# The first feed-forward, dealt out over the attention passes of the next batch

### What does this kernel compute?

```python
# layer 0
x = x + tanh(g_xattn[0]) * xattn0(layernorm(x), ctx_2048)   # 16 heads of 16, 1024 tokens against 2048 keys
#   out = softmax(q k^T) v, with q, k, v and the probabilities rounded to 8-bit steps; out @ Wp + bp
x = x + tanh(g_ffn[0]) * ffn0(layernorm(x))
#   w1, w3, w2 rounded to {-s, 0, s}; g = silu(x w1^T) * (x w3^T); g w2^T; 682 hidden features
# layer 1: a second cross-attention (16 heads of 128, 512 keys to a batch), then a feed-forward in block-scaled numbers
```

### What does the change do?

The feed-forward stage is gone. The work of batch b (transposes, projection, layer norms, hidden blocks, contraction) is cut into 38 slots that begin at pass 34 + 32 b, so that batches 0, 1 and the greater part of 2 fall into the 128 attention passes, and the end of 2 and nearly all of 3 into the key stage, at two slots for each of its 16 steps, with eight slots behind it. On TensorE a slot's work stands between the two halves of the scores. The loops of the attention are unrolled. ScalarE copies h3 out of PSUM beside its Tanh, and GpSimd multiplies by that copy, where VectorE did it. The projection's bias is added to x once at the start by GpSimd. The rounding of w1, w3, w2 moves into passes 4 to 28. The feed-forward's buffers get room of their own.

```diff
--- before.py
+++ after.py
@@ sync: when the last weights are loaded
-            sp.wait_ge(c_y, 2 * NB)
+            sp.wait_ge(ct_y, NB)
@@ gpsimd
+            po.tensor_tensor(bp0, bp0, st[:, 4:5].to_broadcast([P, D]), op=ALU.mult).then_inc(x_gb, 1)
+            po.wait_ge(x_gb, 1)
+            po.tensor_tensor(x, x, bp0.unsqueeze(1).to_broadcast([P, NT, D]), op=ALU.add).then_inc(x_bias, 1)
+            def ffn0_norms(S):
+                for b, s in ffn0_slots(S):
+                    if s == 6:
+                        po.wait_ge(n1_var, b + 1)
+                        po.tensor_tensor(st[:, 232:234], st[:, 230:232], st[:, 128:130], op=ALU.pow).then_inc(n1_rstd, 1)
+                    if 14 <= s < 26 and s % 2 == 0:
+                        j = (s - 14) // 2
+                        po.wait_ge(c_g, HB * b + j + 1)
+                        po.tensor_tensor(hT[:, j, :], hT[:, j, :], h3S[:, j % 2, :], op=ALU.mult).then_inc(c_p, 1)
+                    if s == 32: ...
+            exponent_bias(0, 0)
+            exponent_bias(1, 1)
+            for S in range(NU):
+                if S + 2 < NU:
+                    exponent_bias(S + 2, S + 2)
+                ffn0_norms(S)
-            po.wait_ge(o_used, 2 + 2 * NT)
-            output(0)
...
@@ semaphores and the schedule
+        def ffn0_bank(S, k):
+            return bank(k + (4 if S < NU else 6))
+        def ffn0_slots(S):
+            return [(b, S - 34 - 32 * b) for b in range(NB) if 0 <= S - 34 - 32 * b < 38]
+        LAST_SLOT = 34 + 32 * (NB - 1) + 38
@@ tensor
+            def columns(S, src, done): ...
+            def project(S, b, a): ...
+            def hidden(S, b, j, w, k): ...
+            def contract(S, b, a, j0): ...
+            def ffn0(S):
+                for b, s in ffn0_slots(S):
+                    if s == 0:
+                        pe.wait_ge(o_used, 2 + 4 * (b + 1))
+                        if b:
+                            pe.wait_ge(c_g, HB * b)
+                        columns(S, ON[:, 2 * b:2 * b + 2, :], on_T)
+                    elif s in (2, 3):
+                        project(S, b, s - 2)
+                    elif s == 8:
+                        ...
+                        columns(S, xn, xn_T)
+                    elif 10 <= s < 22:
+                        hidden(S, b, (s - 10) // 2, (w1T, w3T)[s % 2], s % 2)
+                    elif 26 <= s < 30:
+                        contract(S, b, (s - 26) // 2, 3 * (s % 2))
+                    elif s == 36:
+                        ...
+                        columns(S, xn, xq_T)
-            with pe.Fori(0, NT - 1) as tile:
-                for h in range(2, H0 + 2):
-                    step(tile, h)
+            for u in range(NU):
+                if u == 40:
+                    pe.wait_ge(tern_done, 3)
+                if u >= 2:
+                    values(u - 2)
+                if u + 3 < NU:
+                    scores(u + 3, 0)
+                ffn0(u)
+                if u + 3 < NU:
+                    scores(u + 3, 1)
...
                 last.then_inc(v1_mm, 1)
+                ffn0(NU + 2 * t)
+                ffn0(NU + 2 * t + 1)
                 if t:
                     k1_transposes(t - 1)
             k1_transposes(NK - 1)
+            for S in range(NU + 2 * NK, LAST_SLOT):
+                ffn0(S)
-            on_columns(0, 0)
-            project(0, 0)
-            xn_columns(1, xnA, 0)
-            ffn0(0, 2, first=True)
-            with pe.Fori(1, NB - 1) as b:
-                ffn0(b, 3 * b + 1)
-            ffn0(NB - 1, 3 * NB - 2, last=True)
@@ scalar
+                nc.scalar.activation(h3S[:, j % 2, :], ffn0_bank(S - 1, 1 - j % 2)[:, 2 * P:4 * P], ACT.Copy)
+                nc.scalar.activation(hT[:, j, :], ffn0_bank(S - 1, 1 - j % 2)[:, 0:2 * P], ACT.Tanh, scale=0.5).then_inc(c_e, 1)
...
+            exps(0)
+            for u in range(NU):
+                if u + 1 < NU:
+                    exps(u + 1)
+                ffn0(u)
@@ vector
-                link(V.scalar_tensor_tensor(out=h, in0=h, scalar=1.0, in1=bank(1 + k), op0=ALU.add, op1=ALU.mult))
-                V.tensor_tensor(h, bank(4 + k), h, op=ALU.mult).then_inc(c_g, 1)
+                V.scalar_tensor_tensor(out=h, in0=h, scalar=1.0, in1=pair[:, 0:2 * P], op0=ALU.add, op1=ALU.mult).then_inc(c_g, 1)
...
+            for u in range(NU):
+                if u + 2 < NU:
+                    least(u + 2, 0)
+                    least(u + 2, 1)
+                if u == 31:
+                    dve.wait_ge(x_bias, 1)
+                if 4 <= u < 31 and u % 3 == 1:
+                    ternary((u - 4) // 3)
+                if u % H0 == 10:
+                    heads_out(u // H0, 0)
+                if u % H0 == 1 and u > H0:
+                    heads_out(u // H0 - 1, 1)
+                ffn0(u)
+            heads_out(NT - 1, 1)
...
                 if t:
                     k1_norm(t - 1)
-                if t < 9:
-                    ternary(t)
+                ffn0(NU + 2 * t)
+                ffn0(NU + 2 * t + 1)
```

More of the change, by code:

```diff
@@ L83, in build_flamingo @@
         Wo1 = view(late + 4096, [H1, D])
-        WgT = view(take(NC * INT // 2), [NC, INT], bf16)
-        WuT = view(take(NC * INT // 2), [NC, INT], bf16)
-        WdT = view(take(IB * D // 2), [IB, D], bf16)
+        ffn_at = take(3072)
+        WgT = view(ffn_at, [NC, INT], bf16)
+        WuT = view(ffn_at + 1024, [NC, INT], bf16)
+        WdT = view(ffn_at + 2048, [IB, D], bf16)
+        hT = view(ffn_at, [HB, 2 * P])
+        onT = view(ffn_at + 1536, [NC, 2 * P])
+        xnT = view(ffn_at + 2048, [NC, 2 * P])
+        xn = view(ffn_at + 2560, [2, D])
+        h3S = view(raw_at + 6656, [2, 2 * P])
         mask = view(take(2 * SE), [2, SE])
@@ L181, in build_flamingo @@
         qt_zero = sem("qt_zero")
+        x_gb, x_bias = sem("x_gb"), sem("x_bias")
         k0_mm, k0_b, k0_deq, k0_hi, k0_r1, k0_mid, k0_lo = (
@@ L193, in build_flamingo @@
             sem(n) for n in ("k1_mm", "v1_mm", "k1_b", "k1_sq", "k1_ms", "k1_rk", "k1_n", "k1_tr", "k1_ev", "v1_b"))
-        c_on, c_T, c_Ts, c_y, c_yu, c_var, c_rstd, c_xn = (
-            sem(n) for n in ("c_on", "c_T", "c_Ts", "c_y", "c_yu", "c_var", "c_rstd", "c_xn"))
-        c_h, c_e, c_g = sem("c_h"), sem("c_e"), sem("c_g")
+        on_T, on_Ts, xn_T, xn_Ts, xq_T, xq_Ts = (sem(n) for n in ("on_T", "on_Ts", "xn_T", "xn_Ts", "xq_T", "xq_Ts"))
+        pr_y, pr_used, ct_y, ct_used, c_h, c_e, c_g, c_p = (sem(n) for n in ("pr_y", "pr_used", "ct_y", "ct_used", "c_h", "c_e", "c_g", "c_p"))
+        n1_var, n1_rstd, n1_xn, n2_var, n2_rstd, n2_xn = (
+            sem(n) for n in ("n1_var", "n1_rstd", "n1_xn", "n2_var", "n2_rstd", "n2_xn"))
+        def ffn0_bank(S, k):
[3 more added lines that the diff above has]
+        LAST_SLOT = 34 + 32 * (NB - 1) + 38
         q_mm, q_T, q_ss, q_ms, q_r = (sem(n) for n in ("q_mm", "q_T", "q_ss", "q_ms", "q_r"))
@@ L288, in exponent_bias @@
                 po.tensor_tensor(nb1[:, h % 2:h % 2 + 1], nb0[:, h % 2:h % 2 + 1], st[:, 506:507], op=ALU.add).then_inc(nb_ready, 1)
-            with po.Fori(0, NT) as tile:
-                for h in range(H0):
-                    exponent_bias(tile * H0 + h, h)
+            def ffn0_norms(S):
[7 more added lines that the diff above has]
+                        po.tensor_tensor(hT[:, j, :], hT[:, j, :], h3S[:, j % 2, :], op=ALU.mult).then_inc(c_p, 1)
+                    if s == 32:
+                        po.wait_ge(n2_var, b + 1)
+                        po.tensor_tensor(st[:, 232:234], st[:, 230:232], st[:, 128:130], op=ALU.pow).then_inc(n2_rstd, 1)
+            exponent_bias(0, 0)
[4 more added lines that the diff above has]
+                ffn0_norms(S)
             for t in range(NK):
+                ffn0_norms(NU + 2 * t)
+                ffn0_norms(NU + 2 * t + 1)
                 po.wait_ge(k1_ms, t + 1)
@@ L451, in _, with scores @@
             pe.wait_ge(t_free, full[0])
-            def scores(u, h, half):
+            def scores(u, half):
+                done = mx_a if half == 0 else nb_read
+                if u >= 1:
+                    pe.wait_ge(done, u)
                 for n in range(2):
-                    last = nc.tensor.matmul(bank(2 * half + n), QT[:, bass.ds(u, 1), :].rearrange("p a b -> p (a b)"),
-                                            kT[:, (h % H0) // 2, half * 1024 + n * 512:half * 1024 + (n + 1) * 512],
+                    last = nc.tensor.matmul(bank(2 * half + n), QT[:, u, :],
+                                            kT[:, (u % H0) // 2, half * 1024 + n * 512:half * 1024 + (n + 1) * 512],
@@ L458, in scores, with values @@
                                             start=True, stop=True)
                 last.then_inc(sc_done, 1)
[L461 to L471, removed]
+            def values(u):
+                tile, h = u // H0, u % H0
+                half, at = h // 8, h * HD0
+                pe.wait_ge(dt_done[u % 4], (u // 4 + 1) * 16)
@@ L472, in values @@
```

(231 more changed lines are left out.)

75 lines of the change are left out of this document (13 added, 62 removed).

### Where does the old version spend its time?

The page is one execution under the profiler, slowest core; times in us unless marked ns, Lnnn a source line. Parts: engine busy times, 40 slices in busy tenths (PEclk is TensorE's granted clock), DMA queues, the critical chain, the costliest instruction groups (busy, mean ns, idle before and its releaser), DMA issues.

```text
span 1168.9 us, 17599 instructions
## 1 busy us (share of the span) xinstructions
PE 965.7 (83%) x5750; PEld 602.6 (52%) x5794; DVE 904.3 (77%) x1787; ACT 638.8 (55%) x1027; POOL 146.6 (13%) x267
## 2 busy tenths in 40 slices
PE   2776787778777786699689789999999999999765
PEld 1544233333333333344577567777777777777433
DVE  5967899999999999575345267878887887788597
ACT  0568677777777777444111155555555555555533
POOL 5420000000000000022100000101001010110022
PEclk8878556565556557699699899999999999999978
DMA  4400799999999999910000300000000000000000
GB/s 144 158 1 1 131 193 186 181 190 185 181 189 185 181 190 185 224 44 0 1 1 1 108 1 1 1 1 1 1 1 1 1 2 1 1 1 1 1 10 28
DMA packets 277659, 85.05 MB, mean 73 GB/s; under 512 B 266848, under 2 KB 274272, under 8 KB 277344
## 3 DMA queue, kind: packets, MB, share of 16 engines
q1 hardware_dynamic: 273712, 78.40, 34.1%
q10 hardware_dynamic: 3888, 5.91, 1.5%
HBM read 16.14 MB, written 1.05 MB: 15 GB/s over the span
## 4 chain that ended last, share of the span: by engine, by line
PE 47%; issue 37%; DVE 6%; POOL 5%; ACT 3%; DMA 1%; POOLq 1%; ACTq 0%; DVEq 0%; SPq 0%
PE PS L674 10%; PE PS L653 9%; PE PS L663 5%; PE PS L630 5%; PE PS L685 5%; PE PS L575 3%; POOL arena L288 2%; PE PS L584 2%; PE PS L641 2%; PE PS L519 1%; PE PS L525 1%; DMA arena<-in_x 1%; ACT arena L788 1%; PE PS L562 1%; POOL arena L297 1%
## 5 line engine op out<-in xcount | busy, mean ns | idle before, releaser
L1127 DVE TENSOR_SCALAR_CACHE_REDUCE arena<-PS,arena 128x1024 f32<-128x1024 f32 x256 | 334.0, 1313 | 18.5 <-PE PS L456 7.9
L855 ACT ACTIVATE arena<-arena 128x2048 int16<-128x2048 f32 x128 | 256.3, 2002 | 95.9 <-POOL arena L288 95.9
L456 PE MATMUL PS<-arena 128*128 128x512 bf16 x472 | 230.2, 579 | 83.5 <-DVE arena L1127 69.6
L938 ACT ACTIVATE arena<-arena 128x512 f32<-128x512 f32 x128 | 92.4, 722 | 171.4 <-DVE arena L1298 171.4
L653 PE MATMUL PS<-arena 128*128 128x512 f32 x256 | 131.9, 597 | 0.0
L456 PEld LDWEIGHTS PS<-arena 128*128 (+1 forms) x512 | 32.9, 108 | 187.2 <-DVE arena L1127 158.1
L674 PE MATMUL PS<-arena 128*128 128x256 f32 x512 | 127.2, 391 | 1.3 <-ACT arena L948 1.3
L476 PEld LDWEIGHTS PS<-arena 128*128 128x128 f16 x2048 | 82.3, 107 | 69.0 <-issue 57.0
L674 PEld LDWEIGHTS PS<-arena 128*128 128x128 f32 x512 | 92.3, 189 | 31.5 <-ACT arena L948 21.4
L1295 DVE SCALAR_TENSOR_TENSOR arena<-PS,arena 128x512 f32<-128x512 f32 x128 | 95.8, 748 | 1.5 <-POOL arena L323 0.8
L323 POOL TENSOR_TENSOR arena<-arena 128x2 f32<-128x2 f32 x64 | 44.6, 698 | 377.5 <-DVE arena L1282 377.5
(11 more groups left out here) (171 smaller groups left out, 1300.9 us busy)
## 6 DMA issues: line engine op xcount, KB each, us to landing
arena<-in_ctxT SPq DMA_DIRECT2D x4, 512.0 KB, 11.1
arena<-arena SPq DMA_TRANSPOSE x128, 4.5
arena<-in_Wq SPq DMA_DIRECT2D x1, 2048.0 KB, 7.6
arena<-in_Wo SPq DMA_DIRECT2D x1, 2048.0 KB, 13.0
arena<-in_x ACTq DMA_DIRECT2D x1, 1024.0 KB, 10.3
arena<-in_Wg SPq DMA_DIRECT2D x1, 1024.0 KB, 5.8
arena<-in_Wu SPq DMA_DIRECT2D x1, 1024.0 KB, 8.3
arena<-in_Wd SPq DMA_DIRECT2D x1, 1024.0 KB, 10.2
```

What stands on the lines that cost most here:

```text
L456: last = nc.tensor.matmul(bank(2 * half + n), QT[:, bass.ds(u, 1), :].rearrange("p a b -> p (a b)"), kT[:, (h % H0) // 2, half * 1024 + n ...
L855: nc.scalar.activation(e16[:, h % 4, :], nS[:, h % 2, :], ACT.Exp, bias=nb1[:, h % 2:h % 2 + 1], scale=-1.0, accum_out=sA[:, bass.ds(u, 1) ...
L938: nc.scalar.activation(sE[:, j % 2, :], sS[:, j % 2, :], ACT.Exp, bias=st[:, 260 + j % 4:261 + j % 4], accum_out=st[:, 264 + j % 4:265 + j ...
L1127: V.tensor_scalar(nS[:, h % 2, half * 1024:(half + 1) * 1024], PS[:, 2 * half:2 * half + 2, :].rearrange("p a b -> p (a b)"), nsq[:, bass. ...
```

### How fast was the old version?

| what | before |
|---|---|
| median of three runs | 1169.45 us |
| the profiled execution | 1170.74 us, span 1168.9 us |
| PE busy | 965.7 us (83%) |
| DVE busy | 904.3 us (77%) |
| ACT busy | 638.8 us (55%) |
| POOL busy | 146.6 us (13%) |
| granted TensorE clock, mean | 0.822 |

### What was expected?

VectorE was taken to set the attention's pace and TensorE to fill the key stage. 1169.5 - 102 (feed-forward stage) + 31 (VectorE) + 18 (stalls) + 20 (key stage) + 3 (tail) gave 1139.5, predicted as 1139 us, between 1113 and 1166.

### What happened to the run time?

New time over old: 0.9521, so faster.

| what | after |
|---|---|
| median of four runs | 1113.45 us (1112.15 to 1115.09) |
| ratio to the kernel before (1169.19 us beside it) | 0.9521, 95% interval 0.9504 to 0.9539 |
| the profiled execution | 1112.51 us, span 1110.6 us |
| PE busy | 928.4 us (84%) |
| DVE busy | 885.2 us (80%) |

A forecast was written before the change was run, and what follows sets the result against it.

The forecast's parts named there:

- about 102 us go away: Feed-forward stage: removing it saves about 102 us, from the key stage's end to the first query product.
- VectorE sets the price in the attention, +31 us: Attention: returning work on VectorE, 24 us for 2.7 batches plus 9 for nine roundings, some falling into gaps, adds 31 us.
- TensorE's stalls in the attention cost +18 us: Attention: little slack in refilling banks, slots between score halves and low clock in each group's first passes add 18 us.
- The granted clock rose as forecast: Attention: the fuller TensorE should be granted the higher clock level, as at 0.97 in the key stage.
- unrolling counts for nothing: Attention loops: the forecast's sum has no term for unrolling them.
- the key stage grows by +20 us and the tail by +3: Key stage: batch 3 on already full TensorE adds 20 us; last norm and transpose behind it add 3 us.
- The way to slower: Attention: TensorE stays at low level, its 57 us count double, about +105 us replacing 31 and 18: 1193 us; slower 0.10.

### Why was the prediction right in direction and too small in size?

The main cause: the feed-forward stage, 101.6 us in which TensorE worked 82.6 us and VectorE 42.0 us with no other stage's work beside them, is gone, and its work comes back for 25.1 us in the attention and 17.1 us in the key stage. The kernel fell from 1169.2 to 1113.45 us, where 1139 were forecast, between 1113 and 1166. The median lies 0.45 us inside the end of that range, and the same kernel measured again, 1112.66 us, outside it: that the range held is luck. Below, a guest is an operation of the feed-forward that now stands in a pass of the attention, and a slot is the place of one piece of it.

- **That about 102 us go away**: right, 101.6 us.
- **That VectorE sets the price in the attention, +31 us**: the mechanism was right, the size somewhat high. A pass without a guest takes 2.69 us; one with a rounding of the weights takes 3.68, with a residual and its statistics 4.26, with the variances 3.07, with a normalization 3.34, with a gated product 3.02. For a batch this is 2 x (1.57 + 0.38 + 0.65) + 6 x 0.34 = 7.2 us, not 9; batches 0 and 1 in full and 4.6 us of batch 2 make 19, the nine roundings 9: 28 us. The forecast took a batch's work from the busy time of the old stage, where the products were done at full size and the bias was an operation of its own. With the gated product that went to GpSimd put back on VectorE the kernel took 1122.5 us, 9 us more, for 18 products of 0.425 us in the attention.
- **That TensorE's stalls in the attention cost +18 us**: wrong, and the step that failed most. With about half of the guests' matmuls left out there, the kernel took 1109.05 us, about 4 us less, and VectorE's waits for the scores fell from 5.2 us to 0.6. The stall exists as described, at the start of a group of guests while the low level is still granted (two score products took 1.03 us in place of 0.59, and VectorE waited 1.13 us). But only five of the nine groups in the attention start with one, of 0.45 to 1.68 us, 5.1 us in all; the forecast priced the same mechanism at more than three times that. Everywhere else a slot stands between the halves of the scores, where TensorE waited for VectorE anyway: in a pass with two hidden products the 1.03 us of guests just fill that gap, and with one product in place of two TensorE waited 0.44 us there instead. The granted clock rose as forecast, from 0.54 to 0.97 between 254 and 290 us. The Trainium skill (TensorE: Matmul & The Clock Gate, Part 1) says that the throttled state is the default and activity releases it, between two levels of 1.2 and 2.4 GHz. The trace agrees with two such levels: two score products took 1.03 us where 0.50 was granted and 0.59 us where 1.00 was.
- **That unrolling counts for nothing**: left out of the sum, and the second miss. In the loops the two passes of a tile that hold the division of the heads took 3.5 and 3.9 us, unrolled 3.33 each, and the rest 2.70 us for 2.685. The kernel before with its loops unrolled and nothing else took 1161.5 us, 7.6 us less. So the attention's sum is 28 + 4 - 7.6 = 24 us for the 25.1 seen, where 49 were forecast; that is 24 of the 28 us by which the forecast missed the difference of the profiled spans.
- **That the key stage grows by +20 us and the tail by +3**: right in kind, 6 us too much: 17.1 us in all. TensorE fills the stage (82.6 of 84 us). With 22 of the 40 feed-forward products left out there, the stage and its tail were 7.2 us shorter in the trace, and the kernel took 1101.5 us, 11 to 12 us less; the rest of that difference is not explained.
- **The way to slower, TensorE at the low level for all of its 57 us**: it did not come, as the granted clock over the attention rose from 0.59 to 0.78. (Its own terms, 1169.5 - 102 + 105 + 20 + 3, give 1195.5 us, not 1193.) How little room TensorE had left is seen with each guest product issued twice in the attention: 1126.9 us, 13 to 14 us more, with 30.0 us of VectorE's waits for the scores in place of 5.2.

The second layer, which the forecast left alone, took 1.9 us more. Of this 1.6 us lie between its third and its fifth softmax pass, where the granted clock after is 0.72 over 6 us and was 1.00 at the same place before. Why the levels differ there stays open.

### What carries over to other kernels?

Work that leaves a stage of its own and goes into a stage with one full engine costs what it puts on that full engine; price it operation by operation from the new shapes, and put what can be moved (here one product, 9 us) on an idle engine. Work for the engine that waits on the full one costs little while each piece fits in the gap of one pass: here about 4 us for all of it, and 13 to 14 us more when the pieces were doubled. Count the loops separately: if the change unrolls the loop of a stage with a full engine, time the unrolling alone, since it can be a seventh of the gain.

### What did the runs show of the hardware?

- The granted clock did not follow TensorE's busy time. Before, TensorE was busy 28.9 of 36 us between 254 and 290 us at 0.54, and with the loops unrolled and nothing else 27.2 us at 0.62; with about half of the guests' products it was busy 25.7 us at 0.93, with all of them 30.5 us at 0.97. Part of the busy time at the low level is only the longer matmuls (1.03 for 0.59 us), so here a busy share read at the low level did not foretell the level.
- GpSimd took 730 ns for a product of two 128x256 tensors, VectorE 425 ns, 1.7 times. The Trainium skill (GPSIMD Engine Reference, section 4.1, Engine selection) gives about twice for two-input elementwise operations and advises VectorE for them; the trace agrees with the ratio roughly, and here the slower engine was the better place by 9 us, as VectorE was full (344.5 of 367 us) and GpSimd mostly idle (45.1 us).
- GpSimd's one-column addition took 191 ns in the kernel before and 244 ns on average after. The mean mixes several cases: nine of the 128 took 0.84 to 0.90 us, five 0.29 us, and the others 0.19. The nine are those that began 0.16 us into one of VectorE's nine roundings of the weights, and they lasted until the rounding had ended:

```profile
137.40 1.01 DVE L1139 TENSOR_SCALAR arena<-arena 128x1536 f32<-128x1536 f32 x1
137.56 0.90 POOL L306 TENSOR_TENSOR arena<-arena 128x1 f32<-128x1 f32 x1 [2.49 <-DVE arena L1115]
```

  A pass with a rounding was longer by the rounding's own 0.99 us, so the held addition cost the passes nothing. No run was made to isolate it.
